# Two linear terms per group moved between TensorE and VectorE, GpSimd's waits reordered, narrower warm-up products

**Profile.** One profiled execution on the slowest core, in us unless ns is written; L12 is line 12 of the kernel. 1 busy time (PEld: TensorE's weight loads), 2 busy tenths in 40 slices (PEclk: granted clock), 3 DMA queues, 4 the chain that ended last, 5 costly groups with the idle time before them and its releaser, 6 DMA issues.

```text
span 823.0 us, 47970 instructions
## 1 busy us (share of the span) xinstructions
PE 781.2 (95%) x18722; PEld 565.4 (69%) x18722; DVE 675.6 (82%) x2767; ACT 494.1 (60%) x1350; POOL 264.2 (32%) x435
## 2 busy tenths in 40 slices
PE   4978899999999999999999999999998999999986
PEld 2545566777777777777778777777774557888862
DVE  3789888999899998999999998999984227777757
ACT  1588665766676766766676766766667433332325
POOL 2002223443434253443444353443444431000000
PEclk9999999999999999999999999999999999999998
DMA  6954011111111011111111111111112214222105
GB/s 160 353 183 150 21 49 29 30 49 29 45 36 49 23 49 37 34 48 26 46 37 48 24 49 32 40 48 26 34 38 82 49 44 118 78 74 76 51 1 205
DMA packets 57745, 53.56 MB, mean 65 GB/s; under 512 B 10856, under 2 KB 44520, under 8 KB 57064
## 3 DMA queue, kind: packets, MB, share of 16 engines
q1 hardware_dynamic: 56868, 50.63, 20.8%
q10 hardware_dynamic: 708, 0.33, 0.2%
HBM read 34.15 MB, written 12.58 MB: 57 GB/s over the span
## 4 chain that ended last, share of the span: by engine, by line
PE 81%; DVE 6%; DMA 4%; ACT 2%; issue 2%; SPq 2%; POOL 1%; DVEq 0%; POOLq 0%; ACTq 0%
PE PS L1150 73%; DMA big<-in_w_T 3%; PE PS L1295 2%; PE PS L1349 2%; PE PS L1245 2%; PE PS L1266 1%; DMA W_c<-in_coupling_T 1%; PE PS L1374 1%; ACT wo L545 1%; POOL small L453 1%; DVE big L784 1%; DVE big L1135 1%; DMA x_tok<-in_x 1%; DVE W_x L1128 0%; DVE z L936 0%
## 5 line engine op out<-in xcount | busy, mean ns | idle before, releaser
L1150 PE MATMUL PS<-W_c,tanhT 128*32 128x128 f32 x8192 | 275.4, 275 | 22.3 <-DMA W_c<-in_coupling_T 11.5
L1150 PEld LDWEIGHTS PS<-W_c,tanhT 128*32 128x32 f32 x8192 | 223.3, 110 | 49.3 <-ACT tanhT L704 30.8
L1150 PE MATMUL PS<-W_x,arena 128*32 128x256 f32 (+1 forms) x3088 | 210.6, 381 | 1.4 <-ACT arena L627 1.4
L704 ACT ACTIVATE tanhT<-qT 128x64 f32<-128x64 f32 x510 | 102.2, 247 | 167.2 <-DVE qT L942 165.1
L1150 PEld LDWEIGHTS PS<-W_x,arena 128*32 128x32 f32 (+1 forms) x3088 | 98.0, 110 | 43.4 <-issue 2.2
L453 POOL TENSOR_TENSOR small<-small,minus_half 128x16 f32<-128x16 f32 x32 | 96.9, 3028 | 3.6 <-POOL small L449 2.0
L942 DVE STREAM_TRANSPOSE qT<-z 128x64 f32<-128x64 f32 x384 | 69.6, 218 | 0.0
L1150 PE MATMUL PS<-wo,r1T 128*32 128x512 bf16 x1024 | 67.2, 379 | 0.7 <-issue 0.4
L1150 PE MATMUL PS<-wo,arena 128*32 128x512 bf16 x1024 | 67.0, 379 | 0.0
L936 DVE SCALAR_TENSOR_TENSOR z<-PS,cubic 128x64 f32<-128x64 f32 x256 | 45.5, 219 | 23.6 <-PE PS L1150 20.7
L888 DVE SCALAR_TENSOR_TENSOR cubic<-sq,z 128x128 f32<-128x128 f32 x192 | 54.5, 284 | 12.0 <-ACT sq L538 11.9
(11 more groups left out here) (151 smaller groups left out, 1373.1 us busy)
## 6 DMA issues: line engine op xcount, KB each, us to landing
big<-in_w_T SPq DMA_DIRECT2D x2, 4096.0 KB, 17.9
q_tok<-q_ring SPq DMA_DIRECT2D x256, 16.0 KB, 1.8
x_tok<-in_x SPq DMA_DIRECT2D x64, 64.0 KB, 2.0
x_dram<-x SPq DMA_DIRECT2D x64, 64.0 KB, 1.8
v_dram<-v_tok SPq DMA_DIRECT2D x64, 64.0 KB, 1.6
W_x<-v_dram SPq DMA_DIRECT2D x64, 64.0 KB, 2.2
big<-x_dram SPq DMA_DIRECT2D x16, 256.0 KB, 3.4
out_y<-big SPq DMA_DIRECT2D x16, 256.0 KB, 2.0
```

The lines of the kernel that those rows point to most:

```text
L704: nc.scalar.activation(tanhT[:, half(i)], qT[:, half(i)], ACT.Tanh, scale=(IN_SCALE[1:] + [1.0])[stage]).then_inc(S["tanh_ready"], 1)
L1150: return nc.tensor.matmul(o, a, b, start=start, stop=stop)
```

**Starting point.**

| What | Value |
|---|---|
| median of 3 runs | 824.21 us (823.78 to 824.28) |
| the profiled execution: its time, its span | 824.85 us, 823.0 us |
| TensorE (PE) busy | 781.2 us, 95% |
| VectorE (DVE) busy | 675.6 us, 82% |
| ScalarE (ACT) busy | 494.1 us, 60% |
| GpSimd (POOL) busy | 264.2 us, 32% |
| chain that ended last, by engine | PE 81%, DVE 6%, DMA 4%, ACT 2% |

**Reference program.**

```python
def _derivative(q, p, drive, coupling, bias):
    i_couple = jnp.tanh(q) @ coupling.T
    dq = q - q ** 3 / 3.0 - p + drive + i_couple + bias
    dp = EPSILON * (q + ALPHA - BETA * p)
    return (dq, dp)

def _rk4_step(q, p, drive, coupling, bias):
    dq1, dp1 = _derivative(q, p, drive, coupling, bias)
    dq2, dp2 = _derivative(q + 0.5 * DT * dq1, p + 0.5 * DT * dp1, drive, coupling, bias)
    dq3, dp3 = _derivative(q + 0.5 * DT * dq2, p + 0.5 * DT * dp2, drive, coupling, bias)
    dq4, dp4 = _derivative(q + DT * dq3, p + DT * dp3, drive, coupling, bias)
    q_next = q + DT / 6.0 * (dq1 + 2 * dq2 + 2 * dq3 + dq4)
    p_next = p + DT / 6.0 * (dp1 + 2 * dp2 + 2 * dp3 + dp4)
...
x = x + _L0_ffn_ref(_L0_cond_ref(cond_2048, cond_2048, x, L0_cond_coupling, L0_cond_bias), L0_ffn_w1, L0_ffn_w2)
x = x + _L1_ffn_ref(_L1_cond_ref(x, cond_2048[:, None, :], ...), L1_ffn_weight, L1_ffn_bias)
```

**Change tried.** In the groups from 2 on, slots 10 and 13 get their linear term from VectorE (`rest`) and not from TensorE; in groups 0 and 1 all 16 slots get it from TensorE (before: 10 of 16). GpSimd's waits are issued in another order: those on the sum's other inputs first, then `ic_ready`, then the one on VectorE's last instruction. The unread product becomes four of 32 rows by 256 columns (before: one of 128 rows by 512 columns).

```diff
-        LINEAR_ON_PE = (2, 3, 4, 5, 6, 7, 8, 10, 12, 13)
+        LINEAR_ON_PE = (2, 3, 4, 5, 6, 7, 8, 12)
+
+        LINEAR_ALL = 2
+
+        def linear_on_pe(kind, s):
+            return kind < LINEAR_ALL or s in LINEAR_ON_PE
...
             of_slots = [r for r in range(SLOTS) if r not in LINEAR_ON_PE]
-            return n * len(of_slots) + sum(r < s for r in of_slots)
+            if isinstance(n, int) and n < LINEAR_ALL:
+                return 0
+            return (n - LINEAR_ALL) * len(of_slots) + sum(r < s for r in of_slots)
...
-                    if stage < 2 and s not in LINEAR_ON_PE:
-                        wait(pool, "rest_ready", rests_of(n, s + 1))
-                    else:
-                        wait(pool, ("lin3a_ready", "lin4a_ready", "lin4_ready", "v2_ready")[stage], step + 1 + stage // 3)
-                    wait(pool, "ic_ready", slot_of(n, s + 1))
                     if stage == 0:
                         wait(pool, "q_clipped", step)
                         wait(pool, "p_ready", step + 1)
-                        nc.gpsimd.tensor_tensor(p_a[:, :], p_st[:, :], q_ring[:, (t - 1) % TS, :], ALU.add
-                                                ).then_inc(S["p_a_ready"], 1)
...
                     elif stage == 2:
                         wait(pool, "p_b_ready", step + 1)
                         wait(pool, "state_ready", halves_of(n, s))
                         wait(pool, "p_rawed", step)
+                    wait(pool, "ic_ready", slot_of(n, s + 1))
+
+                    if stage < 2 and not linear_on_pe(kind, s):
+                        wait(pool, "rest_ready", rests_of(n, s + 1))
+                    else:
+                        wait(pool, ("lin3a_ready", "lin4a_ready", "lin4_ready", "v2_ready")[stage], step + 1 + stage // 3)
+                    if stage == 0:
+                        nc.gpsimd.tensor_tensor(p_a[:, :], p_st[:, :], q_ring[:, (t - 1) % TS, :], ALU.add
+                                                ).then_inc(S["p_a_ready"], 1)
...
-                    if s in LINEAR_ON_PE:
+                    if linear_on_pe(kind, s):
...
-                mm(PS[:, 7, :], ident[:, :], W_c[:, 0, :], True, True)
+                for cols in COLUMNS:
+                    mm(PS[cols, 7, 0:2 * P], ident[:, cols], W_c[:, 0, 0:2 * P], True, True)
...
-                                   c == 0 and s not in LINEAR_ON_PE, c == KC - 1)
+                                   c == 0 and not linear_on_pe(kind, s), c == KC - 1)
```

More of the change, by code:

```diff
@@ L475, in beside_update @@
                         wait(pool, "state_ready", halves_of(n, s))
-                        nc.gpsimd.tensor_tensor(p_b[:, :], p_a[:, :], z[2][:, :], ALU.add).then_inc(S["p_b_ready"], 1)
                     elif stage == 2:
@@ L480, in beside_update @@
                         wait(pool, "p_rawed", step)
+                    wait(pool, "ic_ready", slot_of(n, s + 1))
[6 more added lines that the diff above has]
+                                                ).then_inc(S["p_a_ready"], 1)
+                    elif stage == 1:
+                        nc.gpsimd.tensor_tensor(p_b[:, :], p_a[:, :], z[2][:, :], ALU.add).then_inc(S["p_b_ready"], 1)
+                    elif stage == 2:
                         nc.gpsimd.tensor_tensor(p_c[:, :], p_b[:, :], z[3][:, :], ALU.add).then_inc(S["p_c_ready"], 1)
```

**Effect.** Change in run time: -0.78%.

| | before | after |
|---|---|---|
| median of 5 runs | 824.28 us (823.78 to 827.97) | 820.10 us (818.30 to 820.58) |
| ratio, 95% interval | | 0.9922 (0.9902 to 0.9943) |
| span of the profiled execution | 823.0 us | 817.6 us |
| TensorE (PE) busy | 781.2 us | 768.3 us |
| VectorE (DVE) busy | 675.6 us | 675.8 us |

A forecast was written before the change was run, and what follows sets the result against it. TensorE was taken to set the pace at slots 10 and 13. Savings of 4.6 us (both slots, 14 groups), 0.7, 1.8 and 1 us sum to 8.1, giving 816.1 us, taken as 816.8 for tighter VectorE; range 812.0 to 822.5 us.

The forecast's parts named there:

- Slot 10: Steady groups: one linear term less on TensorE saves the full 0.22 us a group; VectorE's idle 0.58 us hides the added instruction.
- Slot 13: Steady groups: VectorE has no idle time, state comes about 0.2 us later; TensorE's slack leaves half of 0.22 us saved.
- GpSimd's order, 0.05 us a group: Last stage of a step, where VectorE waits for GpSimd's sum: it leaves sooner, 0.05 us a group, 0.7 us in all.
- Group 0 without a gain: Group 0: the chain runs through the weight load, so shorter unread products bring nothing.
- Narrower products: Last four slots of group 1, first three of group 2: shorter unread products save 0.25 us each, 1.8 us in all.
- Group 1 with fewer VectorE instructions: Group 1, where VectorE is behind: losing its `rest` instructions saves about 0.2 us in each of some five slots, 1 us.
- The way to the other side: Slots 10 and 13: VectorE closes the loop, 14 groups lengthen by 0.2 us twice, 5.6 us, to 829.8 us; slower 0.09.

**Why the prediction was right or wrong.**

A slot is one stage of the recurrence and a group is 16 slots; an unread product is one that TensorE makes and nobody reads. The prediction was 816.8 us from 824.2, a range of 812.0 to 822.5 and faster with a chance of 0.84. Measured were 820.1 us and a ratio of 0.9922: the direction and the range held, and the gain of 7.4 us is larger than the 4.2 us between the medians, though inside the 4.7 to 8.1 us of the ratio's interval. The sum by stages shows better where it was off: 8.1 us forecast for the part up to the last state update, 6.7 us measured.

The main cause of the gain is in the steady groups: one takes 36.84 us instead of 37.14, and over groups 3 to 15 that is 3.96 us. Two things make it together, less 0.08 us that a third takes back. GpSimd's sum for p starts 0.08 us after the state update instead of 0.30, which alone brought a group to 36.98 us and the time from 826.59 to 824.19 us; and the linear term of slot 10 on VectorE takes 0.22 us out of slots 10 to 12, of which only 0.09 us were there with the old order of waits. The linear term of slot 13 on VectorE cost 0.08 us a group. The second cause is the narrower unread products at the turn from group 1 to group 2: alone they took 1.40 us out of eight slots, and the time from 826.59 to 823.85 us (more than the 1.40 us explains). In the whole change these slots are 2.17 us shorter.

- Slot 10, where a linear term less on TensorE was counted in full, 0.22 us a group: right in size (2.387 to 2.169 us) when GpSimd's order goes with it. With the two slots moved and nothing else, GpSimd's sum started 0.37 us after VectorE's last instruction, and VectorE idled 0.32 us for it: slots 10 to 12 got only 0.09 us shorter, slots 13 to 15 0.09 us longer, the group stayed at 37.13 us and the time at 827.23 against 826.59. The prediction added the two parts as independent terms, and they are not.
- Slot 13, half of 0.22 us a group: this step failed. The prediction let VectorE's added instruction delay the state by about 0.2 us and let slack in TensorE's filling work (the products of other layers between the slots) save half of TensorE's 0.22 us. Slots 13 to 15 took 7.12 us instead of 7.04, a loss of 0.08 us, and with slot 13 back on TensorE the group fell from 36.85 to 36.76 us. VectorE's added instruction made slot 13 only 0.07 us longer, and slot 14 got 0.30 us shorter; but slot 15 got 0.30 us longer. What holds these slots is a side chain that the prediction didn't have: a VectorE sum in slot 13, six small GpSimd instructions that make the scale factors of the feed-forward value h, ScalarE's rounding of h, and behind it in ScalarE's order the tanh of slot 14. It ended just in time before. Now slot 14's state came 0.3 us sooner, and the chain not: from the update of slot 12 to the rounding it took 4.78 us instead of 4.69, and that is the loss (7.12 instead of 7.04 us). With one of the GpSimd instructions left out (h is then scaled by another number) slot 15 went from 2.49 to 2.19 us, slots 13 to 15 to 6.82 us, the group to 36.53 us, and the time to 815.97 us, against 825.80 of the kernel before in the same round. The basis of the step was that TensorE is busy for the whole of a stretch of 33.50 us, which isn't a group (37.14 us), and this was read as a proof that TensorE limits. TensorE's row reads 100% with the same products in a group of 37.14 and in one of 36.98 us (GpSimd's order changed alone).
- GpSimd's order, 0.05 us a group: right in direction and in its path (VectorE waits for the sum in the last stage of a step), but too small by a factor of three. It measured 0.16 us a group alone.
- Group 0 without a gain: nothing speaks against it. The weight load ended at 43.88 us after and 43.98 before, and the last state update of group 0 came 0.17 us earlier, where this stage lies between 54.2 and 58.4 us in nine profiles.
- Narrower products, 1.8 us for seven slots: about right in size. They took 1.40 us alone, with the clock falling in both executions. With all linear terms of groups 0 and 1 on TensorE and nothing else the eight slots took 20.41 us, in the whole change 18.66 us, 1.75 us less, with no fall in either; the narrower products are the main difference between these two (GpSimd's order, the other one, left them at 21.00 us when changed alone). That the granted clock stood at 0.57 from 88 to 92 us before was not in the sum, and with the narrower products it wasn't needed: with one GpSimd instruction left out of the changed kernel it fell to 0.67 there, and the eight slots took 18.65 us all the same. What it cost beside the wide products isn't shown.
- Group 1 with fewer VectorE instructions, 1 us: over-sized. Its first 12 slots got 0.36 us shorter. The change there alone took 0.22 us out of these and 0.42 us (20.83 to 20.41) out of the eight slots behind them, and its time gave a ratio of 0.9998 (0.9983 to 1.0014), which can't be told from nothing.

By stages of the profiles, -2.75 us to the first update of group 3 and -3.96 us after that make the -6.7 us by the last state update. The rest of the span took 1.3 us more in this execution, inside the 3 us by which that part differs between the nine profiles.

The way to the other side (VectorE closes the loop in both slots and each added instruction costs 0.2 us a group, 829.8 us) didn't come true in either. Slot 10 got shorter, and the 0.08 us that slot 13 cost come from the side chain: with it shortened, slots 13 to 15 were 0.22 us shorter than before.

The forecast time held in part by luck: the term of slot 13 was too high by 0.19 us a group and GpSimd's order too low by 0.11, so the errors partly cancelled: 0.38 us a group forecast for the three terms, 0.30 measured.

**What to carry to other kernels.**

Where an engine issues several waits in a row, put the one that is satisfied last at the end; and when work moves onto the engine that feeds it, the order can decide how much of the move is left (here 0.09 or 0.22 us a group). Before a term is counted for a slot, follow every chain that enters it: here 3.4 us of tiny GpSimd instructions, whose result ScalarE needs ahead of tanh, took back the whole of what slot 14 gained. A PE row at 100% is no proof that TensorE sets the pace; compare the length of the slots, one by one. And compare over a sum of slots: what one slot gains the next can give back.

**What the runs showed of the hardware.**

- Waits that are already satisfied cost GpSimd time: the sum for p started 0.37 us after the end of the VectorE instruction that it waited for last when four more waits stood behind that one, and 0.15 us after it with none behind it, in slot 6 as in slot 10.
- A power of -1 isn't what makes GpSimd's factors long. It took 0.55 us in the kernel after and 0.66 us before, and the plain product in its place took 0.77 us beside a VectorE instruction that reads two tiles, while the same form took 0.43 us right behind it. The Trainium skill, "GPSIMD Engine Reference", section "1. Specifications", says that GpSimd's way to SBUF is shared with VectorE and contends with VectorE instructions that have two SBUF inputs. The traces agree as far as they go: the fifth factor took 0.44 us before, where it ran beside VectorE's two-input addition for 0.19 us, and 0.64 us after, where it did so for 0.38 us. No run here took the VectorE instruction away.
- The Trainium skill, "Perfetto Trace Analysis", section "GPSIMD Engine Instruction", advises to time GpSimd by the spacing from start to start. Here spans and spacing nearly agree: the product of 0.77 us was followed by the next start after 0.75 us, and that one, of 0.43 us, after 0.40 us.
- The granted clock of TensorE fell in 88 to 92 us before (0.57), with the narrower products alone (0.55) and with one of GpSimd's factors left out of the changed kernel (0.67), and not in the whole change (1.00). In 80 to 88 us TensorE was busy for 4.07, 4.46, 4.85 and 4.84 us: the last two kernels have the same products, were busy for nearly the same time, and differed in the clock. In both the eight slots around it took 18.65 and 18.66 us.
